# Ten row pairs per panel: six made on the chip as three whole chunks instead of five as single pairs

## What was changed

A made unit is now a whole chunk: three of the five chunks, six of the ten pairs, are made; four pairs per panel are loaded. A transpose is 128x2048 instead of 128x1024, and a copy is 32x512 instead of 32x256. The two buffers for transposed blocks and the two for made units are twice as large. To find room for them, x and the small matrices are loaded into the ring's last slot at the start, and x is loaded again near the end of pass 1 into a buffer of transposed blocks, where GpSimd forms 2x + beta chunk by chunk. The first panel's rows are issued between its pieces, then the second panel's pieces. Matmuls with zeros that cleared the accumulators are gone; the first second products start them.

```diff
+UNIT = PIECE
...
-MADE = [(0, 0), (0, 2), (2, 0), (2, 2), (4, 0)]
-LOADED = [(c, t) for c in range(CHUNKS) for t in (0, 2) if (c, t) not in MADE]
+MADE = [0, 2, 4]
+LOADED = [(c, t) for c in range(CHUNKS) for t in (0, 2) if c not in MADE]
 MADES = len(MADE)
 LOADS = len(LOADED)
...
-TAKEN = [("loaded", 0), ("made", 0), ("loaded", 1), ("made", 1), ("loaded", 2),
-         ("made", 2), ("loaded", 3), ("made", 3), ("loaded", 4), ("made", 4)]
+TAKEN = [("loaded", 0, 0), ("made", 0, 0), ("made", 0, 2), ("loaded", 1, 0), ("made", 1, 0),
+         ("made", 1, 2), ("loaded", 2, 0), ("loaded", 3, 0), ("made", 2, 0), ("made", 2, 2)]
 SECOND_AFTER = [0, 1, 1, 1, 1, 1, 1, 1, 1, 2]
...
-        xrow = sb("xrow", [P, CHUNKS * BANK])
...
-        scratch = sb("scratch", [P, (BUFFERS + 2 * MADE_BUFFERS) * PAIR])
+        scratch = sb("scratch", [P, BUFFERS * PAIR + 2 * MADE_BUFFERS * UNIT])
...
-        zeros = sb("zeros", [P, BANK], BF16)
-        matrices_sb = sb("matrices_sb", [P, 2 * P])
...
+        def panel_unit(slot, c):
+
+            at = slot * PANEL + c * PIECE
+            return ring[:, at:at + UNIT]
+
+
+        front_at = (SLOTS - 1) * PANEL
+        xt = ring[:, front_at:front_at + CHUNKS * BANK]
+        x_front = ring[:, front_at + CHUNKS * BANK:front_at + 2 * CHUNKS * BANK]
+        matrices_sb = ring[:, front_at + 2 * CHUNKS * BANK:front_at + 2 * CHUNKS * BANK + 2 * P]
         w_ui = matrices_sb[:, 0:P]
         w_ii = matrices_sb[:, P:2 * P]
...
-        early_at = (CHUNKS + 3) * BANK
+        xrow_at = BUFFERS * PAIR
+        xrow = scratch[:, xrow_at:xrow_at + CHUNKS * BANK]
+        norm_at = xrow_at + CHUNKS * BANK
+        early_at = BUFFERS * PAIR + MADE_BUFFERS * UNIT
...
-            at = (BUFFERS + v % MADE_BUFFERS) * PAIR
-            return scratch[:, at:at + PAIR]
...
+            at = BUFFERS * PAIR + (v % MADE_BUFFERS) * UNIT
+            return scratch[:, at:at + UNIT]
+
+        def made_unit(v):
+
+            at = BUFFERS * PAIR + (MADE_BUFFERS + v % MADE_BUFFERS) * UNIT
+            return scratch[:, at:at + UNIT]
+
+        def quadrant_column(unit, partitions, column):
+
+            blocks = unit.rearrange("p (g c s) -> p g c s", c=QUADS, s=QUAD)
             return blocks[partitions * QUAD:(partitions + 1) * QUAD, :, column, :]
...
-            sp.dma_start(xrow[:, :], x).then_inc(x_loaded, 16)
+            sp.dma_start(x_front, x).then_inc(x_loaded, 16)
...
+                elif slot == SLOTS - 1:
+                    sp.wait_ge(e_ready, CHUNKS)
                 load(k * SLOTS + slot, slot, c)
...
-            def round_of_loads(k, last=False):
-                for u in range(SLOTS):
+            def round_of_loads(k, first=0, last=False):
+                for u in range(first, SLOTS):
                     ahead = [] if last and u == SLOTS - 1 else PIECE_ORDER
                     for m in range(LOADS):
                         load_rows(k, u, m)
-                        for c in ahead[m:m + 1]:
+                        for c in ahead[m:m + 1] if m < LOADS - 1 else ahead[m:]:
                             load_piece(k + (u + 1) // SLOTS, (u + 1) % SLOTS, c)
 
 
+            for c in PIECE_ORDER[:MADES]:
+                load_piece(0, 0, c)
+                load_rows(0, 0, PIECE_ORDER.index(c))
+            for m in range(MADES, LOADS):
+                load_rows(0, 0, m)
+            for c in PIECE_ORDER[MADES:]:
+                load_piece(0, 0, c)
             for c in PIECE_ORDER:
-                load_piece(0, 0, c)
-            round_of_loads(0)
+                load_piece(0, 1, c)
+            round_of_loads(0, first=1)
             with sp.Fori(1, ROUNDS - 1) as k:
                 round_of_loads(k)
             round_of_loads(ROUNDS - 1, last=True)
...
             sp.wait_ge(dve_placed, PANELS * MADES)
             sp.wait_ge(act_placed, PANELS * MADES)
             sp.wait_ge(pool_placed, PANELS * MADES)
+            sp.dma_start(xrow, x).then_inc(x_again, 16)
             sp.wait_ge(made_used, PANELS * MADES)
             for c in range(EARLY):
...
-            def twice_x_and_beta(part):
-
-                step, c = divmod(part, CHUNKS)
-                if step == 0:
-                    pool.wait_ge(e_ready, CHUNKS)
-                    nc.gpsimd.tensor_tensor(chunk(xrow, c), chunk(xrow, c), chunk(xrow, c),
-                                            ALU.add).then_inc(x2_step, 1)
-                else:
-                    pool.wait_ge(x2_step, c + 1)
-                    nc.gpsimd.tensor_tensor(rows(chunk(xrow, c)), rows(chunk(xrow, c)),
-                                            beta_sb[:, :].unsqueeze(1).to_broadcast([P, ROWS8, D]),
-                                            ALU.add).then_inc(x2_step, 1)
-
             for n in range(PANELS * MADES):
                 pool.wait_ge(blocks_turned, n + 1)
                 if n >= MADE_BUFFERS:
                     pool.wait_ge(made_used, n + 1 - MADE_BUFFERS)
                 for q, r in POOL_BLOCKS:
-                    last = nc.gpsimd.tensor_copy(quadrant_column(made_pair(n), r, q),
+                    last = nc.gpsimd.tensor_copy(quadrant_column(made_unit(n), r, q),
                                                  quadrant_column(blocks_of(n), q, r))
                 last.then_inc(pool_placed, 1)
-                if RESIDUAL_FROM <= n < RESIDUAL_FROM + 2 * CHUNKS:
-                    pool.wait_ge(pool_placed, n + 1)
-                    twice_x_and_beta(n - RESIDUAL_FROM)
-                    pool.wait_ge(x2_step, n - RESIDUAL_FROM + 1)
+
+            pool.wait_ge(pool_placed, PANELS * MADES)
+            pool.wait_ge(x_again, 16)
+            for n, c in enumerate(CHUNK_ORDER):
+                nc.gpsimd.tensor_tensor(chunk(xrow, c), chunk(xrow, c), chunk(xrow, c),
+                                        ALU.add).then_inc(x2_step, 1)
+                pool.wait_ge(x2_step, 2 * n + 1)
+                nc.gpsimd.tensor_tensor(rows(chunk(xrow, c)), rows(chunk(xrow, c)),
+                                        beta_sb[:, :].unsqueeze(1).to_broadcast([P, ROWS8, D]),
+                                        ALU.add).then_inc(x2_step, 1)
 
             with pool.Fori(1, CHUNKS - 1) as k:
                 for slot in range(SLOTS):
...
-                nc.vector.tensor_tensor(chunk(e_ht, c), chunk(e_ht, c), chunk(xrow, c),
+                nc.vector.tensor_tensor(chunk(e_ht, c), chunk(e_ht, c), chunk(x_front, c),
...
-                dve.wait_ge(landed[u][MADE[v][0]], k * 16 + (16 + 16 * more))
+                dve.wait_ge(landed[u][MADE[v]], k * 16 + (16 + 16 * more))
                 if not isinstance(k, int) or k > 0 or n >= MADE_BUFFERS:
                     dve.wait_ge(dve_placed, made_count(k, 0, n) + (1 - MADE_BUFFERS))
                     dve.wait_ge(act_placed, made_count(k, 0, n) + (1 - MADE_BUFFERS))
                     dve.wait_ge(pool_placed, made_count(k, 0, n) + (1 - MADE_BUFFERS))
-                nc.vector.transpose(blocks_of(n), panel_pair(u, *MADE[v])).then_inc(blocks_turned, 1)
...
-            dve.wait_ge(x2_step, 2 * CHUNKS)
...
+                dve.wait_ge(x2_step, 2 * (CHUNK_ORDER.index(c) + 1))
                 nc.vector.tensor_tensor(z, z, x_rows, ALU.add).then_inc(gamma_step, 1)
...
-            for c in range(CHUNKS):
-                pe.wait_ge(xw_scaled, c + 1)
-                last = pe.matmul(acc[:, c, :], zeros[:, 0:P], zeros[:, :], start=True, stop=False,
-                                 skip_group_check=True)
             pe.wait_ge(e_ready, CHUNKS)
...
-                kind, m = TAKEN[at]
+                kind, m, t = TAKEN[at]
                 start, stop = at == 0, at == len(TAKEN) - 1
...
-                    last = first_product(u, *MADE[m], made_pair(u * MADES + m), start, stop)
-                    last.then_inc(made_used, 1)
+                    pair = made_unit(u * MADES + m)[:, t * GROUP:t * GROUP + PAIR]
+                    last = first_product(u, MADE[m], t, pair, start, stop)
+                    if t > 0:
+                        last.then_inc(made_used, 1)
...
+                first = isinstance(k, int) and k == 0 and u == 0
...
-                                     start=False, stop=False, skip_group_check=True)
+                                     start=first and f == 0, stop=False, skip_group_check=True)
```

More of the change, by code:

```diff
@@ L90 @@
 EARLY = 2
-RESIDUAL_FROM = 2 * MADES
 def gnn_kernel(nc, adj, adj_rows, x, matrices, columns, lines, out):
@@ L143, in early_piece @@
             return tiles[:, :, h * HALVES + f, :]
-        def panel_pair(slot, c, t):
-            at = slot * PANEL + c * PIECE + t * GROUP
-            return ring[:, at:at + PAIR]
+        def panel_unit(slot, c):
[5 more added lines that the diff above has]
+        matrices_sb = ring[:, front_at + 2 * CHUNKS * BANK:front_at + 2 * CHUNKS * BANK + 2 * P]
         w_ui = matrices_sb[:, 0:P]
@@ L163, in gnn_kernel @@
         xb_stage = scratch[:, (CHUNKS + 2) * BANK:(CHUNKS + 2) * BANK + SLOTS * HALVES * D]
```

(27 more changed lines are left out.)

## What the kernel has to compute

```python
e   = concat(pu0*pu1 * (diag_u*x_u @ W_u) + x_u,  pi0*pi1 * (diag_i*x_i @ W_i) + x_i)
h   = adj @ (adj.T @ e)
x1  = layernorm(x + layernorm(h)*gamma + beta + x)
u   = tanh([x1, t] @ W1 + b1) @ W2 + b2 + adj @ (x1 @ B.T) - adj.sum(1)*(x1 @ B.T)
out = layernorm(x1 + u)
```

## Where the time went without the edit

| | |
|---|---|
| time, median of 3 runs | 629.01 us (628.96 to 629.12) |
| profiled execution | 628.95 us, span 627.2 us |
| TensorE matmuls | 585.5 us busy, 93% |
| VectorE, ScalarE, GpSimd | 347.2, 284.7, 275.5 us busy |
| DMA | 244.58 MB, mean 390 GB/s |
| piece loads (1 MB) / row-pair loads (512 KB) | 178 / 100 |
| first product of panel 1 begins / of panel 19 begins / pass 3 begins | 43.06 / 384.29 / 413.88 us |

### Its profile

How to read it: one execution, slowest core, us unless ns; L and a number is a source line. 1 busy time by engine, 2 the same in 40 slices (tenths; PEclk the granted TensorE clock), 3 DMA queues, 4 the chain that set the end, 5 groups by cost and what they waited for, 6 DMA issues and landing times.

```text
span 627.2 us, 11002 instructions
## 1 busy us (share of the span) xinstructions
PE 585.5 (93%) x3484; PEld 256.3 (41%) x3485; DVE 347.2 (55%) x829; ACT 284.7 (45%) x699; POOL 275.5 (44%) x648
## 2 busy tenths in 40 slices
PE   5559999999999999999999999999999999999893
PEld 5224444444444444444444444434343233333231
DVE  3867899668777678776677776257750000000035
ACT  2556666667666666766657666221112200000011
POOL 0557997666666666666666666200000000003423
PEclk9799999999999999999999999999999999999998
DMA  8999999999999999999999996349999999999992
GB/s 309 422 416 414 417 416 416 416 417 416 417 417 417 419 417 417 418 416 418 419 416 417 418 417 253 134 150 423 420 424 419 423 420 423 420 424 419 423 419 103
DMA packets 41649, 244.58 MB, mean 390 GB/s; under 512 B 4624, under 2 KB 5008, under 8 KB 18448
## 3 DMA queue, kind: packets, MB, share of 16 engines
q1 hardware_dynamic: 41616, 244.20, 95.0%
HBM read 242.87 MB, written 1.31 MB: 389 GB/s over the span
## 4 chain that ended last, share of the span: by engine, by line
PE 50%; DMA 46%; DVE 2%; SPq 1%; ACT 1%; issue 1%; DVEq 0%
DMA scratch<-in_adj_rows 41%; PE acc L803 24%; PE acc L743 10%; PE bank_a L714 7%; PE bank_v L714 5%; DMA ring<-in_adj 4%; PE bank_y L688 1%; PE bank_v L844 1%; PE acc L852 1%; DVE matrices_sb L619 1%; PE bank_v L681 1%; ACT e_ht L522 0%; DVE matrices_sb L623 0%; SPq L308 0%; DVE xrow L667 0%
## 5 line engine op out<-in xcount | busy, mean ns | idle before, releaser
L406 POOL COPY scratch<-scratch 32x256 f32<-32x256 f32 x600 | 239.4, 399 | 142.5 <-PE bank_a L714 50.1
L466 ACT COPY scratch<-scratch 32x256 f32<-32x256 f32 x600 | 241.4, 402 | 76.6 <-PE bank_v L714 30.7
L743 PE MATMUL acc<-ring,y_sb 128*64 128x512 f32 x800 | 202.3, 595 | 0.4 <-ACT y_sb L479 0.4
L803 PE MATMUL acc<-ring,scratch 128*64 128x512 f32 x784 | 173.2, 595 | 4.1 <-DMA ring<-in_adj 3.5
L591 DVE STREAM_TRANSPOSE scratch<-ring 128x1024 f32<-128x1024 f32 x100 | 124.4, 1245 | 86.7 <-ACT scratch L466 52.6
L599 DVE COPY scratch<-scratch 32x256 f32<-32x256 f32 x400 | 166.1, 415 | 6.8 <-PE bank_a L714 1.3
L714 PE MATMUL bank_v<-scratch,e_ht 128*64 128x256 f32 x800 | 106.7, 391 | 13.1 <-DMA scratch<-in_adj_rows 11.1
L714 PE MATMUL bank_a<-scratch,e_ht 128*64 128x256 f32 x800 | 106.1, 386 | 4.8 <-DMA scratch<-in_adj_rows 3.3
L803 PEld LDWEIGHTS acc<-ring,scratch 128*64 128x64 f32 x784 | 54.8, 137 | 115.5 <-issue 106.6
L714 PEld LDWEIGHTS bank_v<-scratch,e_ht 128*64 128x64 f32 x800 | 54.8, 139 | 86.3 <-DMA scratch<-in_adj_rows 40.7
L714 PEld LDWEIGHTS bank_a<-scratch,e_ht 128*64 128x64 f32 x800 | 54.3, 138 | 80.2 <-DMA scratch<-in_adj_rows 35.8
(11 more groups left out here) (73 smaller groups left out, 192.0 us busy)
## 6 DMA issues: line engine op xcount, KB each, us to landing
ring<-in_adj SPq DMA_DIRECT2D x178, 1024.0 KB, 15.6
scratch<-in_adj_rows SPq DMA_DIRECT2D x100, 512.0 KB, 13.7
scratch<-in_adj SPq DMA_DIRECT2D x2, 1024.0 KB, 5.9
xrow<-in_x SPq DMA_DIRECT2D x1, 1280.0 KB, 5.6
out_rows<-xrow SPq DMA_DIRECT2D x5, 256.0 KB, 2.0
columns_sb<-in_columns SPq DMA_DIRECT2D x1, 181.5 KB, 5.5
matrices_sb<-in_matrices SPq DMA_DIRECT2D x1, 128.0 KB, 5.4
lines_sb<-in_lines SPq DMA_DIRECT2D x1, 66.5 KB, 7.0
```

The source lines that it names most:

```text
L406: last = nc.gpsimd.tensor_copy(quadrant_column(made_pair(n), r, q), quadrant_column(blocks_of(n), q, r))
L466: last = nc.scalar.copy(quadrant_column(made_pair(n), r, q), quadrant_column(blocks_of(n), q, r))
L743: last = pe.matmul(acc[h * D:(h + 1) * D, c, :], y_sb[:, f * D:(f + 1) * D], piece(u, c, f, h), start=False, stop=False, skip_group_check= ...
L803: last = pe.matmul(acc[h * D:(h + 1) * D, c, :], weights[:, f * D:(f + 1) * D], early_piece(c, f, h) if early else piece(u, c, f, h), star ...
```

## Expected

The prediction took DMA to pace pass 1 before the change and TensorE after it, with pass 3 DMA-bound. Its sum was 629.0 - 18.0 (pace) - 1.3 (start) = 609.7 us, range 605.0 to 615.0.

## Measured

The kernel now needs 2.5% less time.

The kernel takes 612.95 us (median of 4 runs, 611.49 to 614.38) where the kernel before takes 628.99: a ratio of 0.9745 (95% interval 0.9731 to 0.9759), 16.0 us less.

The account below looks back on a forecast made before the run.

Parts of the forecast that it names:

- The main cause: Pass 1: DMA paces it before; at 7.34 MB per panel instead of 7.86, TensorE sets the pace, about 17.96 us.
- The copies don't take the lead: Pass 1, per panel: VectorE at worst 17.4 us and ScalarE 14.5, estimated 15 and 11.5, so neither sets the pace.
- 18.0 us from the pace: Pass 1, panels 1 to 18: pace falls from 18.96 to about 17.96 us, eighteen times 1.0 us saved.
- The start: Before panel 1: one pair fewer (0.52 MB) precedes its first pair, so TensorE begins about 1.3 us before 43.06.
- Nothing on the path: Panel 19: x's second load and doubling run while DMA is free, needed only after the last second products; no cost.
- pass 3: The kernel's last pass: DMA-bound, it simply starts earlier; no gain or loss of its own in the sum.
- The strongest way to the other side: Pass 1: two unit buffers serialise VectorE with TensorE; pace 19.1 us or more, kernel about 632 us; chance of slower 0.04.

## Review

### Why the prediction was right in its cause and 3 us off in its size

- **The main cause, shown.** Before, the transfers set the pace of pass 1 (7.86 MB per panel at 417 GB/s); making six instead of five of the ten row pairs on the chip takes 0.52 MB off each panel, and TensorE sets the pace instead. The kernel went from 628.99 to 612.95 us. Measured both ways: with five pairs made again, singly as before, and the rest of the change kept, pass 1 ended where it did before (402.26 and 402.25 us; 634.5 us in all), and with six made and one of the four loaded pairs left out as well, the pace stayed at 17.96 us per panel while the transfers fell to 377 GB/s (614.2 us). The prediction named this pace, 17.96 us, from the one panel of the kernel before whose data had all arrived; it came out as 305.25 us for the 17 panels 2 to 18.

- **The copies don't take the lead: right.** The prediction gave VectorE, which transposes and copies the made pairs, 17.4 us per panel at most and 15 by estimate; it was 14.9. Six pairs made singly, with 58 us more work on ScalarE, took 613.0 us: the whole-chunk form brings no time of its own.

- **18.0 us from the pace, eighteen panels at 1.0 us each: too much by 1.8.** The sum divided the span from the start of panel 1 to that of panel 19 by eighteen (18.96 us) and let panel 1 gain like the rest. Without panel 1 the pace before was 18.91 us, and panel 1 took 19.8 us before and 19.75 after. In both kernels TensorE had waited for its first pair (1.8 and 3.1 us) and ran the first 5 us at a mean granted clock of 0.66, between the two levels of 1.2 and 2.4 GHz; with the wait filled by matmuls whose results are unused the clock was 1.00 and panel 1 took 18.2 us. Panels 2 to 19 gave 16.2 us.

- **The start: 1.3 us expected from one pair fewer to load ahead of panel 1, 2.1 measured in the profiled execution.** There the first pair of panel 1 landed at 40.93 us and panel 1 began at 40.98. In the profiled executions of the four variants with six made pairs it began at 41.64 to 41.90 us, 1.2 to 1.4 before the 43.06 of the kernel before: the expected size holds, and the other 0.8 us was luck of one execution.

- **"Nothing on the path" for the second load of x and its doubling: the step that failed.** The prediction had both done in panel 19, ahead of their use. The load alone delays nothing: with it kept and GpSimd's sums 2x + beta left out, the stretch between the passes took 11.6 us, as before the change. But GpSimd waited 5.6 us for it, and its sums, done before in pass 1, so ran on to 392.1 us while VectorE normalised the first batch. VectorE's sums of two operands in SBUF ended only after the GpSimd operation at work: 0.90 and 1.31 us for 0.30 each, 1.6 us between the passes. Without GpSimd's sums both took 0.29 us, and the median fell from 612.95 to 611.54. The Trainium skill, "SBUF — State Buffer", section "Summary: rules for kernel authors", says that when a VectorE instruction has two SBUF inputs while a GpSimd instruction reads SBUF, the one issued second fully blocks until the first finishes. The traces agree: the delayed sums began second and end about 0.15 us after GpSimd's, while the statistics that read PSUM kept their 0.36 us beside it.

- **The miss by numbers.** For the profiled execution: forecast -19.3; the start gave 0.8 more, the pace 1.8 less, the sums 1.6 less and pass 3 0.7 more, which is -17.4 (measured 628.95 - 611.49 = 17.5). The median lies another 1.5 us above that execution, the shortest of the four. It was helped by luck at the start, and its pass 3 of 212.6 us is the shortest of the profiled executions with six made pairs (212.6 to 214.0). Matmuls that only kept TensorE at work before panel 1 brought the runs to 611.20 to 611.94 us, so the start of panel 1, late or slow, very likely has a part in the excess and the spread. That it is all of them is not shown: the profiled execution with these matmuls was 0.8 us ahead when pass 3 began and had lost that at the end. How much is panel 1's and how much pass 3's in the runs that weren't profiled stays open. The range, 605 to 615, held.

- **The strongest way to the other side**, transposes and copies of a whole unit in series with TensorE, did not come about: the trace has no wait of TensorE between panels 2 and 19.

### What to carry to other kernels

When a resource paces a loop, look for the panel or tile whose data had all arrived: its length is the pace after the change, and the gain ends there however much more is taken off. Inside such a loop nothing makes up for a late or slow start: here panels 2 to 19 took the same 323.2 us in five profiled executions, wherever panel 2 began. And work that moves off an engine's idle time can be off the chain of waits itself and still hold up its neighbour: GpSimd's operations beside VectorE's sums of two SBUF operands cost VectorE their remaining length, 0.6 and 1.0 us here.

### What the runs showed that was not expected

- With seven matmuls added whose results nobody uses the kernel took 611.48 us instead of 612.95, and the runs spread over 0.7 us instead of 2.9; after TensorE's wait of 3.1 us the granted clock was 0.66 for 5 us, and 1.00 when the wait was filled.
- A 128x128 sum on VectorE can take 1.31 us instead of 0.29 with no wait in the trace's list of waits: the delay is within the instruction's own length, so it shows in the durations alone.
- Loading 32 GB/s less (377 for 409) brought no faster panel at all, though the DMA share before that was still 1.00.
- Before the change TensorE was busy for 98% of panels 2 to 18 (316.51 of 321.42 us) and yet didn't set the pace: with the same matmuls these panels then took 305.27 us. Of the 16.2 us that went, only 4.9 had shown as idle time.
